# The engine that makes the edge masks: VectorE instead of GpSimd

### Which function is being tuned?

```python
def gnn(feature, graph, weight, wq, wk):
    output = einsum('bni,io->bno', feature, weight)
    q = einsum('bni,io->bno', feature, wq)
    k = einsum('bni,io->bno', feature, wk)
    alpha = einsum('bno,bmo->bnm', q, k)
    alpha = maximum(alpha, 0.0) * (graph != 0)
    alpha = softmax(alpha, axis=1)
    return einsum('bnm,bmo->bno', alpha, output)

out = layernorm(x + gnn(x, adj, weight, wq, wk))   # x: (128, 128, 512), adj: int32 (128, 128, 128)
```

### What does the change do?

The eight `tensor_scalar` operations that turn an adjacency tile into a mask are issued by VectorE. The waits for the loaded tile and for the buffer's last reader move with them. The places in VectorE's stream are: ahead of `plain_mask` for the first two pairs, behind `y_u2_add` in `half` for the next four, and, for the last two, both behind `divide(r, 1)` in the tail.

```diff
--- before.py
+++ after.py
@@ -1442,6 +1442,15 @@
                 dve.wait_ge(v_u2, n - FIRST + 1)
                 add(vt[s][:, 0, :], v_cols(v_c, s), vt[s][:, 0, :]).then_inc(v_c12, 1)
 
+            def edges(r, k):
+
+                q, s = r * 4 + k, k % 2
+                dve.wait_ge(adj_loaded[s], (r * 2 + k // 2 + 1) * 16)
+                if there(r, k - 2):
+                    dve.wait_ge(masked_done, q - 1)
+                nc.vector.tensor_scalar(kept[s][:, :, :], adj_in[s][:, :, :], 0.0, 0.0, ALU.is_equal, ALU.is_equal
+                                        ).then_inc(kept_done, 1)
+
             def keep(b, alpha, t):
 
                 return nc.vector.scalar_tensor_tensor(out=masked[:, b, :], in0=alpha, scalar=0.0, in1=kept[t][:, b, :],
@@ -1526,6 +1535,8 @@
                     v_u2_add(r, k)
                 if there(r, k + 2):
                     y_u2_add(r, k + 2)
+                if there(r, k):
+                    edges(r, k)
                 if r * 4 + k == FIRST:
                     x_lo_part(0, 5, A12, S1, 3, x_lo_a)
                 if there(r, k - 1):
@@ -1715,6 +1726,7 @@
             m_lo_of(S1, mt[:, m_t1, :, :], 3)
             m_lo_of(A22, mt[:, m_t4, :, :], 5)
             x_lo_part(0, 2, S1, S4, 2, x_lo_s)
+            edges(0, 0)
             plain_mask(0, 0)
             plain_f_low(0, 0)
             x_lo_part(0, 2, A12, S1, 3, x_lo_a)
@@ -1727,6 +1739,7 @@
             divide(0, 0)
             p_low(0, 0)
             plain_u_low(1)
+            edges(0, 1)
             plain_mask(1, 0)
             plain_f_low(1, 0)
             plain_mask(1, 1)
@@ -1764,6 +1777,8 @@
             variance(r, 0)
             v_rest_low(r, 1)
             divide(r, 1)
+            edges(r, 2)
+            edges(r, 3)
             v_u3_c22(r, 2)
             p_low(r, 1)
             mask_first(r, 2)
@@ -1911,18 +1926,7 @@
                 low(both_slots(wy_lo[:, 1, 1, :]), each_pair(yt[1][:, 1, :]), both_slots(wy_hi[:, 1, 1, :])
                     ).then_inc(y_lo_done, 1)
 
-            def edges_here(r, k):
-
-                q, s = r * 4 + k, k % 2
-                pool.wait_ge(adj_loaded[s], (r * 2 + k // 2 + 1) * 16)
-                if there(r, k - 2):
-                    pool.wait_ge(masked_done, q - 1)
-
-            def keep(r, k):
-
-                s = k % 2
-                nc.gpsimd.tensor_scalar(kept[s][:, :, :], adj_in[s][:, :, :], 0.0, 0.0, ALU.is_equal, ALU.is_equal
-                                        ).then_inc(kept_done, 1)
+
 
             def root(r, k):
 
@@ -1937,14 +1941,10 @@
             def half(r, k):
 
                 j = k % 2
-                if there(r, k):
-                    edges_here(r, k)
                 if j == 1 and there(r, k + 1):
                     y_diff(r, k + 1)
                 if j == 0 and seven_y(r, k):
                     y_lo_c12(r, k + 1)
-                if there(r, k):
-                    keep(r, k)
                 if r * 4 + k == FIRST:
                     s1_s3(r, k + 4)
                     s2_s4(r, k + 4)
@@ -1988,12 +1988,10 @@
             for k in range(2, 4):
                 s1_s3(0, k)
                 s2_s4(0, k)
-            edges_here(0, 0)
-            keep(0, 0)
+
             w_sum(S1, block_of(w_raw, 1, 2), block_of(w_raw, 1, 1), 0)
             w_sum(S2, block_of(w_raw, 2, 2), wt[:, S1 - A22, :, :], 1)
-            edges_here(0, 1)
-            keep(0, 1)
+
             w_sum(S3, block_of(w_raw, 2, 2), block_of(w_raw, 1, 2), 0)
             w_sum(A22, block_of(w_raw, 2, 1), wt[:, S2 - A22, :, :], 2)
             w_low(S2)
@@ -2015,18 +2013,14 @@
             r = rounds - 1
             half(r, 0)
 
-            edges_here(r, 1)
             y_diff(r, 2)
-            keep(r, 1)
             y_lo_first_slot(r, 2)
             root(r, -1)
-            edges_here(r, 2)
-            keep(r, 2)
+
             y_lo_second_slot(r, 2)
             pool.wait_ge(last_x_hi, 1)
             low(last_a21[1], raw[1][:, 0, :].rearrange("p (c n) -> p c n", c=2), last_a21[0]).then_inc(last_x_lo, 1)
-            edges_here(r, 3)
-            keep(r, 3)
+
 
             y_lo_c12(r, 3)
             root(r, 0)
```

### What did one profiled run look like?

The page is one execution under the profiler, slowest core; times in us unless marked ns, Lnnn a source line. Parts: engine busy times, 40 slices in busy tenths (PEclk is TensorE's granted clock), DMA queues, the critical chain, the costliest instruction groups (busy, mean ns, idle before and its releaser), DMA issues.

```text
span 131.8 us, 2319 instructions; the slowest of 8 cores (130.3 to 131.8 us)
## 1 busy us (share of the span) xinstructions
PE 123.8 (94%) x756; PEld 111.6 (85%) x756; DVE 107.4 (81%) x237; ACT 84.5 (64%) x212; POOL 76.8 (58%) x97
## 2 busy tenths in 40 slices
PE   6899999999999999999999999999999999999930
PEld 2367888888999989889899999999999999997910
DVE  0259789779999799899799796979928888799892
ACT  4133686887230897654983987577467889859750
POOL 0000000999999999997689868155133556912960
PEclk9999999999999999999999999999999999999998
DMA  3898999910000004737257312601266063055065
GB/s 57 171 334 249 375 186 320 258 44 0 2 0 5 0 2 119 279 92 224 55 152 220 101 40 108 216 0 40 101 163 182 2 204 114 0 179 144 0 248 229
DMA packets 7851, 17.18 MB, mean 130 GB/s; under 512 B 672, under 2 KB 1696, under 8 KB 7840
## 3 DMA queue, kind: packets, MB, share of 16 engines
q1 hardware_dynamic: 7696, 16.78, 42.5%
q10 hardware_dynamic: 144, 0.26, 0.5%
HBM read 12.85 MB, written 4.19 MB: 129 GB/s over the span
## 4 chain that ended last, share of the span: by engine, by line
PE 74%; DVE 12%; DMA 6%; issue 3%; ACT 2%; SPq 1%; DVEq 0%; ACTq 0%
PE banks L457 61%; PE banks L797 6%; DMA wqk_raw<-in_wqk 6%; PE banks L706 6%; DVE p_lo L1496 2%; DVE wy_lo L1351 2%; PE banks L718 1%; DVE vt L1354 1%; DVE x_in L1779 1%; DVE xo_lo L1351 1%; DVE v_lo L1351 1%; ACT wy_hi L1166 1%; SPq L387 1%; DVE last_stats L1849 1%; ACT wq_hi L1096 0%
## 5 line engine op out<-in xcount | busy, mean ns | idle before, releaser
L457 PE MATMUL banks<-xo_hi,m_hi 128*128 128x256 f32 (+1 forms) x88 | 27.5, 312 | 0.0
L457 PE MATMUL banks<-xo_lo,m_hi 128*128 128x256 f32 (+1 forms) x88 | 27.4, 312 | 0.0
L457 PE MATMUL banks<-xo_hi,m_lo 128*128 128x256 f32 (+1 forms) x88 | 27.4, 312 | 0.0
L457 PE MATMUL banks<-wy_hi,xo_hi 128*128 128x384 f32 (+1 forms) x80 | 26.3, 329 | 0.0
L457 PE MATMUL banks<-wy_hi,xo_lo 128*128 128x384 f32 (+1 forms) x80 | 26.1, 326 | 0.0
L457 PE MATMUL banks<-wy_lo,xo_hi 128*128 128x384 f32 (+1 forms) x80 | 26.0, 325 | 0.0
L457 PEld LDWEIGHTS banks<-xo_hi,m_hi 128*128 128x128 f32 x88 | 16.5, 188 | 1.3 <-DVE yt L1354 0.2
L457 PEld LDWEIGHTS banks<-xo_hi,m_lo 128*128 128x128 f32 x88 | 16.5, 188 | 1.1
L457 PEld LDWEIGHTS banks<-xo_lo,m_hi 128*128 128x128 f32 x88 | 16.5, 188 | 1.1
L457 PEld LDWEIGHTS banks<-wy_hi,xo_hi 128*128 128x128 f32 x80 | 15.1, 189 | 0.7 <-DVE wy_lo L1351 0.4
L1863 POOL TENSOR_TENSOR wy_lo<-w_raw,wy_hi 128x512 fp32r<-128x512 f32 x2 | 2.6, 1304 | 22.2 <-ACT wy_hi L1107 22.2
(11 more groups left out here) (181 smaller groups left out, 331.2 us busy)
## 6 DMA issues: line engine op xcount, KB each, us to landing
x_in<-in_x SPq DMA_DIRECT2D x8, 512.0 KB, 5.0
raw<-in_xt SPq DMA_DIRECT2D x6, 512.0 KB, 4.9
out_y<-x_in SPq DMA_DIRECT2D x6, 512.0 KB, 3.5
wqk_raw<-in_wqk SPq DMA_DIRECT2D x3, 512.0 KB, 8.5
w_raw<-in_w SPq DMA_DIRECT2D x2, 512.0 KB, 13.2
wqk_raw<-in_xt SPq DMA_DIRECT2D x2, 512.0 KB, 6.5
adj_in<-in_adjt SPq DMA_DIRECT2D x8, 128.0 KB, 5.5
out_y<-x_in SPq DMA_DIRECT2D x3, 256.0 KB, 2.1
```

What stands on the lines that cost most here:

```text
L457: last = nc.tensor.matmul(to, lt[:, c, :], rt[:, c, :], start=opens and c == n == 0, stop=c == 1 and n == 2, skip_group_check=not opens)
```

### What were the times without the change?

| what | before |
|---|---|
| median of 3 runs | 133.97 us (133.69 to 134.13) |
| the profiled execution: its time, span of its slowest core | 133.59 us, 131.8 us |
| TensorE busy (matmul) | 123.8 us (94%) |
| VectorE busy | 107.4 us (81%) |
| ScalarE busy | 84.5 us (64%) |
| GpSimd busy | 76.8 us (58%) |
| GpSimd on `kept` | 9.9 us in 8 operations |
| granted TensorE clock of the cores | 0.987 to 0.998 of full speed |

### What did the forecast say?

TensorE, busy 94% of the span, was taken to bound the kernel, so lightening GpSimd wins little; the terms summed to minus 0.1 to plus 0.1 us, giving 133.95 us, range 133.4 to 134.6 us.

### Faster or slower?

Slower: a run takes 1.8% more time than it did.

The changed kernel took 136.55 us (median of 4, 136.37 to 137.21) against 133.83 us before (median of 4, 133.24 to 134.13): a ratio of 1.0184, 95% interval 1.0129 to 1.0239. It is 2.7 us slower. The device time is that of the slowest of eight cores, and the change spread them: in the profiled execution the spans lie between 130.9 and 134.6 us, before between 130.3 and 131.8 us. Over all four executions the mean span of a core is 132.8 us, against 131.1 us in the profiled execution before.

What follows compares the result with a forecast made beforehand.

Steps and rivals of the forecast that it cites:

- most masks fall where VectorE runs ahead of TensorE. Two places are tight.: Along VectorE's stream: eight added masks, about 2.4 us, matter only near 61 us (third mask) and in the tail (last two).
- the 0.2 us wait stays or halves: TensorE's wait for VectorE's p_lo near 65 us: plus 0.3 us from the third mask, about 0.4 us given back.
- the lighter GpSimd: Near 58 us GpSimd, three microseconds lighter, no longer slows VectorE's 128x512 subtraction (1.07 against 0.68 us): about 0.4 us back.
- The price of a mask: Each mask on VectorE was estimated at 0.3 us, from a cast of the same 128x256 size at 0.29 us.
- The prediction's way to be slower: Masks at 0.6 us or more overrun the tail gap by 0.4, lengthen the 65 us wait by 0.3: 134.7 us; slower 0.24.
- the sum: Effects near 61 to 65 us and in the tail together: minus 0.1 to plus 0.1 us, no change.
- VectorE's gap in the tail: Before 112.80 us VectorE waited 0.85 us for TensorE; the last two masks, 0.6 us, fall into it, only excess costs.

### Why was the prediction wrong?

The prediction was 133.95 us, no change; 136.55 us was measured.

- **The main cause.** The masks of the first two pairs were put into the stretch from 28 to 50 us, in which VectorE works without a gap that could absorb them, and VectorE came out of it 2.25 us late (core 1). A part of that reached TensorE: its matmul near 56 us, which takes `wy_lo`, the low part of an operand that VectorE makes, came 0.5 to 2.1 us late on the eight cores. It waited for `wy_lo` 0.7 to 2.1 us on six of them, and on none before. With only these two masks moved to VectorE the mean span of a core at full clock rose by 1.0 us, and with the other six alone by 0.5 us. With all eight moved, but the first two in the two idle gaps near 26 us, it rose by 0.3 and 0.5 us on two chips, against 1.2 us for the changed kernel on the second of them, and the matmul near 56 us was on time on seven of the eight cores at full clock.
- **The step that failed** is "most masks fall where VectorE runs ahead of TensorE. Two places are tight." The prediction looked for tight places among TensorE's waits before the change, and 0.2 us near 65 us was the only one. But a wait of zero tells nothing of how much time was left. Near 56 us `wy_lo` was already the last input to come: before the change, on core 4, it ended at 56.43 us and the matmul that needs it started at 56.48 us, 0.41 us behind the last one where 0.23 us was the pace. Followed back, it hung on a block sum, `yt`, that VectorE makes 5 us earlier, by way of ScalarE, whose 1.27 us of idle time (core 1) was all that stood in between. VectorE was about 2.1 us late with `yt`, and TensorE waited 0.7 us. With the two masks in the gaps VectorE was 1.1 to 1.4 us late with `yt`, and this way cost nothing.
- **A second step failed, and it is smaller:** "the 0.2 us wait stays or halves", from 0.3 us for the third mask and 0.4 us that the lighter GpSimd gives back. The relief came: the subtraction near 58 us that took 0.98 to 1.10 us on the eight cores took 0.68 us on all of them. But the third mask took 0.28 to 0.75 us, over 0.5 us on five cores, and TensorE waited 0.2 to 0.5 us for `p_lo`, the low part of the softmax weights, on five cores, where it had waited 0.2 us on one. From the matmul near 56 us to the product with `p_lo` it took 8.2 to 8.6 us before, 8.5 to 8.7 us with the six later masks on VectorE, and 8.2 us with the third mask on GpSimd. So the third mask cost about 0.3 us.
- **The price of a mask** was right where GpSimd was idle (0.28 us for an estimate of 0.3 us), and wrong in the stretch that mattered: the first took 1.38 us. It ran beside a subtraction of GpSimd and ended 0.14 us after that (39.28 and 39.14 us). The second ended 0.16 us after GpSimd's operation of that time (48.14 and 47.98 us), the third 0.14 us (64.27 and 64.13 us). The Trainium skill, "SBUF — State Buffer", section "Who interferes with whom", says that such a VectorE operation in a two-port mode and a GpSimd operation lock each other out of a shared pair of ports for a whole instruction; the trace agrees, with the three ends above and the same distance of 0.14 to 0.16 us for 37 of 48 masks. That the masks run in such a mode is not seen directly. The prediction's way to be slower had such a price, 0.6 us or more beside a busy GpSimd, but looked for its cost near 65 us and in the tail only.
- **The lighter GpSimd** was no help on balance ahead of 50 us: its own subtractions came earlier and met others of VectorE, and with no mask left in the stretch VectorE was still 0.5 to 0.95 us late at 49 us. That the meeting of the two is the reason is argued from their times, and no run here separates it.
- **The load was not in the sum.** SyncE loads `x_in`, the rows of x for the residual, only once VectorE has made the last `xo_lo` of this stretch, so 2.25 us of lateness became a load issued late. On three of eight cores VectorE then waited 1.2 to 2.4 us for it. With the residual that needs the load moved behind `wy_lo`, that wait was gone and TensorE waited at most 0.7 us near 56 us, but up to 1.1 us for `p_lo`, and the mean span stayed 1.4 us above before. So the load is a way by which the lateness arrives, not its cause.
- **The step from the cores to the device time.** A core lost 1.7 us in the mean and the slowest of eight 2.7 us. On the slowest core of the profiled execution a wait of 2.0 us was followed by 3.3 us at half the granted clock, worth about 1.5 us by an estimate from the distances of its matmuls. The prediction had no such second price of a wait.
- **What was right:** the masks of the last two pairs fit into VectorE's gap in the tail. They took 0.87 us in place of 0.6 us and still left 0.21 us of it, and from the product with `p_lo` near 65 us to the end no core took longer than before (66.4 to 66.8 us after, 66.5 to 66.9 us before).

What stays open: why the load of `x_in` came late on three cores and not on the others, and why the clock fell on one core and not on another after the same wait. They make the difference between 0.5 us and over 3 us for one lateness, and no run here shows why.

### What carries over to other kernels?

An engine that never shows up in the bottleneck's waits may have little slack. Before work is added to its stream, look at that stretch of its timeline: where it has no idle time, every operation added moves all that follows, the loads that wait for it included. Then follow what it hands on, through other engines too, up to the bottleneck: the idle time on that way is the slack. Here it was 1.3 us, on ScalarE, and VectorE became more than 2 us late. The same two operations were nearly free some 13 and 21 us earlier, in gaps of 0.9 and 0.7 us whose operands were already there.

### What did the runs show of the hardware?

- An operation of 0.28 us on VectorE takes up to 1.38 us beside GpSimd. Across the cores the eight masks took 0.28 us at least and 0.88 to 1.38 us at most, and 37 of the 48 masks ahead of the last pairs ended 0.14 to 0.16 us behind an operation of GpSimd; work taken from GpSimd is not cheap on VectorE while GpSimd stays busy.
- Making GpSimd lighter did not make VectorE faster in the crowded stretch: on core 1 an `xo_lo` of 128x768 elements took 2.05 us in place of 1.15 us, beside a subtraction of GpSimd where before it ran beside GpSimd's second mask. Near 52 us two pieces of VectorE did become faster there, a `wy_lo` with 0.42 us in place of 1.29 us and two `xo_lo` with 0.91 us in place of 1.84 us.
- After 2.0 us without work and three matmuls at full pace TensorE ran at half its clock for 3.3 us on core 1, and after 2.1 us core 4 kept the full clock.
- On a slower TensorE the change cost nothing: the cores of chip B with a granted clock near 0.82 took 144.31 us with the changed kernel and 144.35 us before, and in the profiled execution of the changed kernel TensorE was busy 15.00 us of the 15 us from 55 to 70 us on all six of them.
